# Causal mask copied into the scores' banks by ScalarE instead of multiplied in by TensorE, with another order inside the layers

**Profiler page.** How to read it: one execution, slowest core, us unless ns; L and a number is a source line. 1 busy time by engine, 2 the same in 40 slices (tenths; PEclk the granted TensorE clock), 3 DMA queues, 4 the chain that set the end, 5 groups by cost and what they waited for, 6 DMA issues and landing times.

```text
span 1324.0 us, 35980 instructions
## 1 busy us (share of the span) xinstructions
PE 1216.8 (92%) x14352; PEld 813.7 (61%) x14352; DVE 956.4 (72%) x1979; ACT 693.4 (52%) x1215; POOL 833.1 (63%) x690
## 2 busy tenths in 40 slices
PE   8899999969999789999989998999899989996687
PEld 4586668757888556565656565565556565653465
DVE  2584458876776688788778877887878787873476
ACT  1002058845555466556555665666565655651375
POOL 0243443237888799796868786878677877760043
PEclk9897999989999899999999999999999989997799
DMA  8001000030110012022211221122111211201000
GB/s 348 0 1 48 25 1 1 1 146 25 48 48 25 0 19 55 15 42 49 53 33 21 53 51 33 20 53 52 34 37 36 49 35 34 39 15 17 1 1 16
DMA packets 112711, 52.23 MB, mean 39 GB/s; under 512 B 105624, under 2 KB 106520, under 8 KB 111920
## 3 DMA queue, kind: packets, MB, share of 16 engines
q1 hardware_dynamic: 112560, 49.97, 14.6%
HBM read 36.83 MB, written 0.52 MB: 28 GB/s over the span
## 4 chain that ended last, share of the span: by engine, by line
PE 78%; DVE 7%; issue 5%; POOL 5%; ACT 3%; DMA 1%; SPq 0%; POOLq 0%; DVEq 0%
PE ps L351 77%; POOL x_res L1443 1%; ACT scratch L795 1%; DVE scratch L1021 1%; POOL ghid_low L1443 1%; POOL scratch L1443 1%; ACT region_h L795 1%; DVE y L1024 1%; POOL region_h L1443 1%; ACT xs_high L795 0%; DMA w<-in_w 0%; PE ps L459 0%; DVE srow L1021 0%; DVE ps L1021 0%; DVE smax L1304 0%
## 5 line engine op out<-in xcount | busy, mean ns | idle before, releaser
L795 ACT ACTIVATE scratch<-ps 128x512 f32<-128x512 f32 x310 | 181.7, 597 | 215.5 <-PE ps L351 192.5
L1443 POOL TENSOR_TENSOR ghid_low<-region_h,ghid_high 128x512 fp32r<-128x512 f32 x94 | 129.8, 1407 | 122.1 <-ACT ghid_high L795 120.8
L1443 POOL TENSOR_TENSOR swp_odd<-swp_odd,trig 128x512 f32<-128x512 f32 x96 | 123.0, 1281 | 53.7 <-DVE swp_odd L1285 53.7
L795 ACT ACTIVATE region_h<-ps 128x512 f32<-128x512 f32 x144 | 85.3, 594 | 119.8 <-PE ps L351 118.1
L1443 POOL TENSOR_TENSOR scratch<-scratch,trig 128x512 f32<-128x512 f32 x96 | 122.6, 1277 | 33.9 <-DVE scratch L1285 33.7
L1443 POOL TENSOR_TENSOR x_res<-x_res,scratch 128x512 f32<-128x512 f32 x48 | 64.8, 1353 | 120.8 <-DVE scratch L1024 88.7
L351 PEld LDWEIGHTS ps<-w,region_a 128*64 128x64 f32 x1536 | 86.3, 142 | 57.4 <-issue 56.3
L351 PE MATMUL ps<-w,region_a 128*64 128x128 f32 x1536 | 110.2, 288 | 9.4 <-DMA w<-probt 7.5
L351 PE MATMUL ps<-xs_high,w_high 128*128 128x512 f32 x192 | 88.1, 459 | 24.8 <-issue 15.1
L351 PE MATMUL ps<-scratch,const 128*32 128x64 f32 (+1 forms) x3096 | 93.9, 256 | 11.1 <-DVE scratch L1285 4.6
L1443 POOL TENSOR_TENSOR probn<-prob,srec 128x256 f32<-128x256 f32 x96 | 59.2, 616 | 68.5 <-DVE srec L1317 68.2
(11 more groups left out here) (221 smaller groups left out, 3161.3 us busy)
## 6 DMA issues: line engine op xcount, KB each, us to landing
l2w<-in_l SPq DMA_DIRECT2D x24, 512.0 KB, 4.1
region_a<-in_gw SPq DMA_DIRECT2D x9, 768.0 KB, 4.3
w<-probt SPq DMA_DIRECT2D x192, 32.0 KB, 2.0
w<-probt_odd SPq DMA_DIRECT2D x192, 32.0 KB, 2.0
region_b<-in_l SPq DMA_DIRECT2D x1, 4612.0 KB, 25.3
region_a<-in_ew SPq DMA_DIRECT2D x2, 2048.0 KB, 12.6
l2w<-in_l SPq DMA_DIRECT2D x6, 384.0 KB, 3.7
region_b<-in_l SPq DMA_DIRECT2D x1, 2068.0 KB, 7.7
```

The lines of the kernel that those rows point to most:

```text
L795: return nc.scalar.activation(out, in_, func, **kw)
L1443: return nc.gpsimd.tensor_tensor(out, a, b, op)
```

**Old kernel.**

| what | before |
|---|---|
| median of three runs | 1325.66 us (1320.65 to 1328.88) |
| the profiled execution, time | 1325.82 us |
| the profiled execution, span | 1324.0 us |
| TensorE busy | 1216.8 us (92%) |
| TensorE weight loads busy | 813.7 us (61%) |
| VectorE busy | 956.4 us (72%) |
| GpSimd busy | 833.1 us (63%) |
| ScalarE busy | 693.4 us (52%) |
| chain that ended last | PE 78%, DVE 7%, issue 5%, POOL 5%, ACT 3%, DMA 1% |

**Reference program.**

```python
def attn_layer(x, Wqkv, qs, ksc, Wo):            # 16 heads of 64
    q, k, v = split(x @ Wqkv, 3)
    q, k = l2norm(q) * qs, l2norm(k) * ksc
    q = q * cos * scale + rotate_half(q) * sin * scale
    k = k * cos / scale + rotate_half(k) * sin / scale
    sim = einsum('bhie,bhje->bhij', q, k) * 8.0
    sim = where(j > i, -max, sim)
    return (softmax(sim) @ v) @ Wo

def ffn_layer(x, g, bln, W1, b1, W2, b2):
    xn = (x - mean) / sqrt(var + 1e-05) * g + bln
    a, gate = split(xn @ W1 + b1, 2)
    return a * gelu(gate) @ W2 + b2

for i in range(6):
    x = attn_layer(shift_tokens(x), ...) + x
    x = ffn_layer(shift_tokens(x), ...) + x
```

**Change tried.** The identity products of the mask are taken out of `scores`. Instead ScalarE copies the mask from a constant in SBUF into both banks (`mask`), after `front` of the step before has left them, and all score products accumulate on it; one pair of products ahead of the layers prepares the banks. TensorE's wait for the scores' inputs (`scores_ready`) moves ahead of the last product of the weighted values. The products of the layer norm's bias go from the scores' bank to the norms' bank, and ScalarE copies them out. `inverse_norms` runs one step later and ahead of `norm_logs`; the slots of the feed-forward part move; the loads of W1 and W2 become one; some semaphores are merged.

```diff
-BIAS_STEP = 8
-LAGS = dict(logs=1, inverse=1, scores=2, front=2, exps=3, sums=3, shares=3, turned=4, weighted=5, gather=5)
-WEIGHTED_AT = 1
-PE_AT = dict(out=((4, 0), (4, 2), (4, 3), (4, 3)), centre=(5, 1), var=(5, 2), gates=((6, 0), (6, 2), (6, 2)), ups=((6, 3), (7, 0), (7, 2)), down=(7, 2))
-ACT_AT = dict(square=(5, 3), scale=(6, 0), gates=(6, 5), high=(7, 5), v=(12, 5), qk0=(13, 5), qk1=(2, 5))
-DVE_AT = dict(attended=(5, 1), apply=(5, 4), ups=((7, 0), (7, 3), (7, 3)), out=(7, 4))
+BIAS_STEP = 10
+LAGS = dict(mask=2, logs=1, inverse=2, scores=2, front=2, exps=3, sums=3, shares=3, turned=4, weighted=5, gather=5)
+WEIGHTED_AT = 2
+PE_AT = dict(out=((3, 3), (4, 1), (4, 3), (4, 3)), centre=(5, 0), var=(5, 3), gates=((6, 2), (6, 3), (6, 3)), ups=((6, 3), (7, 0), (7, 3)), down=(7, 3))
+ACT_AT = dict(square=(5, 4), scale=(6, 2), gates=(7, 0), high=(7, 5), v=(12, 5), qk0=(13, 5), qk1=(2, 5))
+DVE_AT = dict(attended=(5, 0), apply=(5, 4), ups=((6, 4), (7, 2), (7, 2)), out=(7, 4))
...
@@ norms, on TensorE
+                if k == BIAS_STEP:
+                    pe.wait_ge(S["in_ff"], l * 16 + 16)
+                    pe.wait_ge(S["a_lp"], l + 1)
+                    for c in range(2 * FIC):
+                        m = mm(bank(2 * (k % 2))[:, NORM_N + c:NORM_N + c + 1], w1[:, c * P:(c + 1) * P], lpf[:, 1:2],
+                               True, True, skip_group_check=True)
                 m.then_inc(S["a_ss"], 1)
 
-            def scores(l, k):
+            def scores_ready(l, k):
+                if not live(l, k, "scores"):
+                    return
+                l, k = of(l, k, "scores")
                 if after(l, k, 1):
                     pe.wait_ge(S["a_sub"], l * STEPS + k)
                 pe.wait_ge(S["a_rot"], l * 2 * STEPS + 2 * (k + 1))
-                if k == BIAS_STEP:
...
-                for hh in range(2):
-                    mm(bank(4 + hh)[:, 0:TH * SEQ], identb, causal, True, False, skip_group_check=True)
+                pe.wait_ge(S["a_mk"], l * STEPS + (k + 1))
+
+            def scores(l, k):
                 for t in range(TH):
...
@@ weighted, on TensorE
+                        if (t, hh) == (TH - 1, 1):
+                            scores_ready(*step)
                         m = mm(bank(6, slice(hh * DH, (hh + 1) * DH))[:, t * P:(t + 1) * P],
...
@@ layer, on TensorE
                     between(l, k, 0)
+                    between(l, k, 1)
                     if live(l, k, "weighted"):
                         cleared(l, k)
-                        weighted(*of(l, k, "weighted"))
-                    between(l, k, 1)
+                        weighted(*of(l, k, "weighted"), (l, k))
+                    else:
+                        scores_ready(l, k)
+                    between(l, k, 2)
                     if live(l, k, "scores"):
                         scores(*of(l, k, "scores"))
-                    between(l, k, 2)
                     between(l, k, 3)
...
@@ on ScalarE
+            def mask(l, k):
+                if after(l, k, 1):
+                    act.wait_ge(S["a_sub"], l * STEPS + k)
+                else:
+                    act.wait_ge(S["a_bits"], 1)
+                activate(ps[:, 4 * HALF:6 * HALF].rearrange("p (h n) -> p h n", h=2)[:, :, 0:TH * SEQ],
+                         part(const, CONST, "causal").unsqueeze(1).to_broadcast([P, 2, TH * SEQ]), ACT.Copy)\
+                    .then_inc(S["a_mk"], 1)
...
                     feed_forward(l, k, 0)
+                    feed_forward(l, k, 1)
+                    feed_forward(l, k, 2)
+                    feed_forward(l, k, 3)
                     if live(l, k, "exps"):
                         exponents(*of(l, k, "exps"))
-                    feed_forward(l, k, 1)
+                    if live(l, k, "mask"):
+                        mask(*of(l, k, "mask"))
                     if k < STEPS:
                         squares(l, k)
-                    feed_forward(l, k, 2)
+                    if k < STEPS and k % HP < TH:
+                        values(l, k // HP, 2 * (k % HP))
+                    if live(l, k, "inverse"):
+                        inverse_norms(*of(l, k, "inverse"))
                     if live(l, k, "logs"):
                         norm_logs(*of(l, k, "logs"))
-                    if live(l, k, "inverse"):
-                        inverse_norms(*of(l, k, "inverse"))
+                    feed_forward(l, k, 4)
                     if k < STEPS and k % HP < TH:
-                        values(l, k // HP, 2 * (k % HP))
-                    feed_forward(l, k, 3)
-                    feed_forward(l, k, 4)
+                        values(l, k // HP, 2 * (k % HP) + 1)
                     if live(l, k, "gather"):
                         gather(*of(l, k, "gather"))
                     feed_forward(l, k, 5)
-                    if k < STEPS and k % HP < TH:
-                        values(l, k // HP, 2 * (k % HP) + 1)
...
@@ steps, on VectorE
                         turned(*of(l, k, "turned"))
-                    feed_forward(l, k, 0)
                     if live(l, k, "sums"):
                         sums(*of(l, k, "sums"))
+                    feed_forward(l, k, 0)
                     feed_forward(l, k, 1)
-                    feed_forward(l, k, 2)
                     if k < STEPS:
                         turn(l, k)
+                    feed_forward(l, k, 2)
                     feed_forward(l, k, 3)
```

More of the change, by code:

```diff
@@ L145, in program @@
         pbd = w0[:, 0:2 * UN * P]
+        shift = sb("shift", 2 * FIC)
         probts = probt, sb("probt_odd", UN * SEQ)
@@ L212, in per_pos @@
             return ap.unsqueeze(1).to_broadcast([parts, rows, SEQ])
-        names = """in_x_w0 in_const in_k16 in_ew1 in_ew2_l1 in_l3 in_wqk0 in_wqk1 in_wv in_wo in_w1 in_w2 stored
+        names = """in_x_w0 in_const in_k16 in_ew1 in_ew2_l1 in_l3 in_wqk0 in_wqk1 in_wv in_wo in_ff stored
             prep l0_lora l0_weff l0_low l0_lowm l0_up l0_hid l0_low2 l0_lowm2 l0_out l0_y f0_gate f0_relu
@@ L221, in program @@
             xg_whole xg_high xg_low c2_xh c2_xl c2_g c2_sg c2_u c2_a hid_high hid_low c2_dn c2_out c2_v
-            a_lp a_tab a_xs a_vt a_pr a_sq a_swp a_rotm a_rot a_ss a_ln a_r a_s a_qf a_sm a_sc a_mx a_sub a_p
+            a_lp a_bits a_tab a_xs a_vt a_pr a_sq a_swp a_rotm a_rot a_ss a_ln a_r a_mk a_s a_qf a_sm a_sc a_mx a_sub a_p
             a_den a_rec a_tp a_xh a_xhs split_h split_v split_qk0 split_qk1 a_pn a_pv a_o a_wo f_v1
-            f_xs f_ce f_sq f_var f_ln f_rs f_b f_xn f_up f_gg f_u f_dn f_v2 x3 a_vp a_lps
-            a_tabs f_ga c3_t c3_th c3_s c3_xt c3_xte c3_d c3_ex c3_t3 c3_pt c3_bd c3_pool c3_u""".split()
+            f_xs f_ce f_sq f_var f_ln f_rs f_bp f_b f_xn f_up f_gg f_u f_dn f_v2 x3 a_vp
+            a_tabs f_ga c3_t c3_th c3_s c3_xt c3_xte c3_d c3_ex c3_t3 c3_pt c3_pool c3_u""".split()
         S = {n: sem(n) for n in names}
@@ L250, in program @@
         l2_parts = {"wv": L2W["wv"], "wqk0": (L2W["wqk"][0], mid), "wqk1": (mid, L2W["wqk"][1]),
-                    "wo": L2W["wo"], "w1": L2W["w1"], "w2": L2W["w2"]}
+                    "wo": L2W["wo"], "ff": (L2W["w1"][0], L2W["w2"][1])}
         SPLITS, SPLIT_AT = {"v": 12, "qk0": 13, "qk1": 2}, 12
@@ L309, in _ @@
                     if at == HP + 1:
-                        next_weights(l, "w1", "f_up", NH * FIC * l)
-                        next_weights(l, "w2", "f_dn", NH * l)
+                        next_weights(l, "ff", "f_dn", NH * l)
             sp.wait_ge(R3["add"], NH * E)
@@ L617, in scores, with weighted @@
                 m.then_inc(S["a_s"], 1)
-            def weighted(l, k):
+            def weighted(l, k, step):
                 j, hp = divmod(k, HP)
@@ L656, in ff_gate @@
                 if c == 0:
-                    pe.wait_ge(S["in_w1"], l * 16 + 16)
+                    pe.wait_ge(S["in_ff"], l * 16 + 16)
                     pe.wait_ge(S["f_xn"], l * NH + (j + 1))
@@ L671, in ff_down @@
             def ff_down(l, j):
-                pe.wait_ge(S["in_w2"], l * 16 + 16)
+                pe.wait_ge(S["in_ff"], l * 16 + 16)
                 at = FIC * (l * NH + j)
@@ L741, in layer @@
                         norms(l, k)
+            pe.wait_ge(S["c2_v"], NH)
+            for hh in range(2):
+                m = mm(bank(4 + hh)[:, 0:TH * SEQ], identb, causal, True, True)
+            m.then_inc(S["a_bits"], 1)
             layer(0)
@@ L781, in _ @@
                 m.then_inc(S["c3_s"], 1)
-            pe.wait_ge(S["c3_pt"], RT // 2)
-            pe.wait_ge(S["c3_bd"], RT // 2)
+            pe.wait_ge(S["c3_pt"], RT)
             pe.wait_ge(S["c3_xte"], NH)
@@ L887, in exponents @@
                 activate(prob[:, :], srow[:, :], ACT.Exp).then_inc(S["a_p"], 1)
+            def mask(l, k):
[6 more added lines that the diff above has]
+                    .then_inc(S["a_mk"], 1)
             def norm_logs(l, k):
                 act.wait_ge(S["a_ss"], l * STEPS + (k + 1))
+                if k == BIAS_STEP:
```

(15 more changed lines are left out.)

**Predicted.** The prediction took TensorE to bound the six attention layers, busy 117.88 of 125 us in one. Removed identity products (17 us) and waits covered by the new order (6 us) summed to 23 us, so 1303 us, range 1284 to 1327.

**Outcome.** Faster: a run takes 1.4% less time than it did.

| what | before | after |
|---|---|---|
| median | 1323.56 us, 4 runs (1320.65 to 1328.88) | 1306.84 us, 4 runs (1304.54 to 1313.31) |
| ratio to before | | 0.9863, 95% interval 0.9833 to 0.9893 |
| the profiled execution, time | | 1304.98 us |
| the profiled execution, span | | 1303.2 us |

The account below looks back on a forecast made before the run.

Parts of the forecast that it names:

- the likeliest case: The whole kernel becomes faster by over 1%, chance 0.62, against 0.27 within 1% and 0.11 slower by over 1%.
- 17 us for the products: Scores of every step: removing two identity products returns about 0.21 us of TensorE, counted in 80 of 96 steps.
- 6 us for the order: Layer norm, attended values and gelu: the new order covers more of TensorE's waits, 0.5 us per half over 11 halves.
- The long stall at a half's end: Last up product, scores' front and residual at each half's end: order kept, so nothing counted.
- ScalarE has room for the copy: ScalarE in every step: one added copy of 256 elements, 0.40 us each, 6.4 us a layer, which it has room for.
- The way to the other side: ScalarE's copy between exponential and squares delays every step 0.40 us, 38 us against 20, giving 1344 us; slower: chance 0.11.

**Why the prediction was right in its sum and wrong in its shares.**

The main cause of the 18 us (ratio 0.9863, 1306.84 us) is the new order, and in it two waits of TensorE for ScalarE. With the new order alone, TensorE still writing the mask, the kernel took 1311.67 us against 1324.12: 12.6 us, some two thirds of the whole. With only the layer norm's centre product and the first gate product put back to their old places, the changed kernel took 1323.60 us. The two steps concerned were 1.16 us longer in each half layer, 12.8 us over the 11 halves that have feed-forward work; the profiled executions show another 4.9 us of that rise in the first steps of layers.

- *The predicted time, 1303 us, and its side.* Measured 1306.84 us, inside 1284 to 1327, and faster by over 1% as the likeliest case had it. The two terms of the sum, 17 us for the products and 6 us for the order, were both mis-sized: they brought 5.6 and 12.6 us. That their sum, 23 us, came near the 18 measured is luck, as the two errors have opposite signs.
- *The identity products give back 0.21 us in 80 of 96 steps, 17 us.* This term failed. With the mask by ScalarE's copy alone, in the old order, the kernel gained 5.6 us (ratio 0.9958, 0.9936 to 0.9980). The products were worth 0.21 us of TensorE, but TensorE does not end every step. In the old order steps 5 and 6 did not move (6.73 to 6.72, and 9.12 us): TensorE waited longer there for ScalarE, 0.49 instead of 0.38 us for the copy of the attended values and 0.87 instead of 0.74 for the gelu. Steps 1 and 2, which have values to project and no feed-forward work, did gain, from 5.87 and 5.86 to 5.68 and 5.72 us. In the new order steps 1 to 3 kept next to nothing: TensorE stood 0.12 us for the bank that the values go through, which ScalarE, busy with the mask, emptied late, and 0.08 us ahead of the norms. With the second product of the values moved behind the scores both were gone, and steps 1 and 2 fell from 5.82 and 5.77 to 5.63 and 5.71 us, though step 3 grew and a layer's 15 steps behind its first gained only 0.23 us. Step 6 kept nothing in the new order either: 8.48 us with the products and without, as the wait for the gelu was 0.21 us with them and 0.32 without. The steps at the end of a half, which I had excluded, did gain: with the copy alone the one ending the first half went from 9.75 to 9.60 us and the last of a layer from 12.62 to 12.26.
- *The new places cover waits, 0.5 us a half, 6 us.* That other work covers waits was right; the size is half of what it is, and the account of step 5 was wrong. The order alone shortened step 5 by 0.36 and step 6 by 0.64 us. I took 0.60, 0.49 and 0.68 us of ScalarE's instructions on the chain for waits, and a share of them by guess; TensorE's idle time at these two products was 0.38 and 0.74 us. In step 5 I named the variance product's place behind the scores, where it stood before as well. What moved is the centre product, ahead of the weighted values, whose 1.03 us now lie between it and the variance product and cover the 0.38. In step 6 the weighted values start 1.03 us earlier, ahead of the first gate product; ScalarE turns to the gelu 3.47 us behind their start instead of 3.05, since it is still busy with the norms when they are done, and 0.6 us of the 1.03 are left.
- *The long stall at a half's end, counted as nothing.* The last step of a layer went from 12.62 to 12.15 us in the mean of four layers, 1.9 us in all. As the copy alone brought most of it (12.26 us) and the order alone next to nothing (12.56), it belongs to the term of the products.
- *ScalarE has room for the copy.* It has, by its busy time, 77.76 us of a layer's 122.62. But room is not place: without copy and mask the kernel took 1300.33 us, about 6 us less, of which 3.8 us fall in the first layer of one execution. There steps without values and feed-forward work take 5.82 us with the copy and 5.51 without, because the copy stands between the exponential and the squares that VectorE awaits. Behind the squares it cost that layer next to nothing, and cost later layers 0.20 and 0.32 us in steps 5 and 6 instead: there it delayed the copy of the attended values, and the mask itself, for which TensorE waits ahead of the last weighted product.
- *The way to the other side, 0.40 us in every step, 1344 us.* It named the right queue, but the wait shows in few steps and for a third of its length, 0.12 us.

The two moved products were not tried one by one; their shares, 0.36 and 0.64 us a half, are read from the steps. Why step 3 grew when the values were moved, and what else cost time when the two products were put back, stays open.

**What to carry to other kernels.**

A kernel whose bottleneck engine is busy 94% of a stage can still hide two different prices. Work taken from that engine pays only in the steps where no other engine's release comes last: here 20 us of products brought 5.6. An idle time at a fixed place can pay nearly in full in every repetition: here 0.36 of 0.38 us. So price removed work step by step, from the starts of successive steps, and look for the bracketed idle times of the bottleneck engine before counting its products. An engine that is free for more than a third of the time still delays whatever stands behind the new instruction in its queue, so ask of each added instruction which buffer is released later.

**What the runs showed of the hardware.**

The first step of a layer, behind the jump of the loop, is the same work in layers 2 to 5 but took 5.65 to 8.54 us across all traces. TensorE stands idle before it, and what it is granted afterwards decides. Two first steps of one execution, that of the changed kernel with the second product of the values behind the scores, as stretches (us, PE, PEld, DVE, ACT, POOL busy, PEclk, DMA share, GB/s):

```profile
680.44:688.84 8.40, 8.40 (x125) 5.99 (x125) 4.20 (x11) 3.32 (x7) 4.28 (x4) 0.64 0.34 82
804.44:810.09 5.65, 5.65 (x125) 4.06 (x125) 3.53 (x9) 3.21 (x7) 2.52 (x3) 1.00 0.45 104
```

The granted clock was 0.64 and 1.00 of 2.4 GHz in the mean, the lower one a mixture of 1.2 and 2.4 GHz. The idle ahead was nearly the same, 3.52 us before the slow step and 3.58 us before the fast one, so in these traces its length does not tell which of them comes. The Trainium skill (TensorE: Matmul & The Clock Gate, What's actually happening) states two levels, half and full rate. The products agree: in the slow step's first 4 us they start 0.43 us apart, in the fast one 0.23. With four such jumps the first steps alone can move a run by several us, as much as the copy costs, which is why parts of this size were read from the other steps.
